# Channel sums moved from VectorE to TensorE, pooled stores to the sync queue, and a new order of the pooling, gate and attention steps

## The diff under test

The sum over channels is no longer taken from the transposes by VectorE. TensorE multiplies `mixed` with a matrix of ones that marks the strips, in four matmuls of 256 columns on four groups of 32 output columns, and VectorE copies the result (128x256, of which 16 lanes are used) to SBUF. The statistics that are transposed are the maxima alone, 32 columns in place of 64. Maxima and sums of a tile are stored by two DMAs from the sync queue in place of one from ScalarE's queue; the loads of the taps are split in halves, each behind the stores it needs. The gate's arguments are made two tiles ahead, and the gate one tile ahead. Both parts of the mix follow each other on TensorE; the transposes and sums of a tile come last in its step. The attention of a tile comes six steps after its mix in place of eight, and what follows it moves likewise. The scratch of the first norm's statistics lies in the taps' buffer.

```diff
-STATS = ROWS * 2 * CH
+STATS = ROWS * CH
...
-LAG_TR = 1
-LAG_STAT = 2
-RAMP = 7
-LAG_ATT = 8
-LAG_SIG = LAG_ATT + 1
+LAG_STAT = 1
+LAG_ATT = 6
 LAG_MULT = LAG_ATT + 1
-LAG_ADD = LAG_ATT + 3
-STEPS = TILES + LAG_ADD
+LAG_ADD = LAG_ATT + 2
+LAG_SQ = LAG_ATT + 3
+RAMP = LAG_ATT - 1
+AHEAD = 2
+STEPS = TILES + LAG_SQ + 1
 PART_N = TILES * N
-LAG_STORE = 9
-LAG_LOAD = 12
+LAG_STORE = 8
+LAG_LOAD = 11
 PACE = 6, 5
-LAST_ATTS = TILES - 7
+LAST_ATTS = TILES - LAG_ATT
...
-        ps_parx, ps_pary = ps[:, 7, 256:260], ps[:, 7, 260:266]
-        ps_st = ps[0:STATS, 7, 0:P]
+        ps_sum = ps[:, 7, 0:HW2]
+        ps_st = ps[0:STATS, 7, HW2:HW2 + P]
+        ps_parx, ps_pary = ps[:, 7, 384:388], ps[:, 7, 388:394]
...
-        bnx = sb("bnx", [P, TILES, 2, 6])
+        sumT = sb("sumT", [P, 3, HW2])
+        bnx = arena[:, MRING * N:MRING * N + TILES * 12].rearrange("p (t r k) -> p t r k", t=TILES, r=2)
...
-        def pooled_rows(k):
-            return bass.AP(pooled_d.tensor, (k * ROWS + 3) * 2 * SROW + 3, [[SROW, 2 * ROWS], [1, W]])
+        def max_rows(k):
+            return bass.AP(pooled_d.tensor, (k * ROWS + 3) * 2 * SROW + 3, [[2 * SROW, ROWS], [1, W]])
+        def sum_rows(k):
+            return bass.AP(pooled_d.tensor, ((k * ROWS + 3) * 2 + 1) * SROW + 3,
+                           [[P, CH], [2 * SROW, ROWS], [1, P]])
...
-        def store_pooled(eng, n):
-            eng.dma_start(pooled_rows(n), statT[:, n % 3, :]).then_inc(pooled_out[n % 3], 16)
+        def pooled_there(eng, n):
+            eng.wait_ge(pooled_out[n % 3], 32 * (n // 3 + 1))
...
-            def load_taps(n):
+            def store_pooled(n):
+                if n == 0:
+                    sp.wait_ge(zeroed, 16 * -(-2 * SH // P))
+                sp.wait_ge(statT_done, n + 1)
+                sp.dma_start(max_rows(n), statT[:, n % 3, :]).then_inc(pooled_out[n % 3], 16)
+                sp.wait_ge(sumT_done, n + 1)
+                sp.dma_start(sum_rows(n), sumT[0:P:8, n % 3, :]).then_inc(pooled_out[n % 3], 16)
+            def load_taps(n, half):
                 slot = im_slot(n)
-                if n // 2 >= IMRING:
+                if half == 0 and n // 2 >= IMRING:
                     sp.wait_ge(att_done, 2 * (n // 2 - IMRING) + 2)
-                for s in range(SUB):
-                    tile = min(n + s // 2, TILES - 1)
-                    if s % 2 == 0:
-                        sp.wait_ge(pooled_out[tile % 3], 16 * (tile // 3 + 1))
+                pooled_there(sp, min(n + half, TILES - 1))
+                for s in range(2 * half, 2 * half + 2):
                     sp.dma_start(im[im_lanes(n), slot, s, :], taps(n, s)).then_inc(im_in[slot], 16)
...
-            for step in range(TILES + 2):
-                taps_first = step >= TILES - 4
-                if taps_first and step < TILES + 2:
-                    load_taps(step - 2)
+            for step in range(TILES + 1):
+                if step < TILES:
+                    store_pooled(step)
+                if 0 <= step - 2:
+                    load_taps(step - 2, 1)
+                if 0 <= step - 1:
+                    load_taps(step - 1, 0)
                 for n in range(STORED):
                     if paced(LAG_STORE, n) == step:
                         store_y(n)
                     if paced(LAG_LOAD, n) == step:
                         load_x(n + RESIDENT)
-                if step >= 2 and not taps_first:
-                    load_taps(step - 2)
+            load_taps(TILES - 1, 1)
...
-            for step in range(EARLY, STEPS):
-                if step < TILES:
-                    wait_garg(pool, step)
+            for step in range(EARLY - AHEAD, STEPS):
+                if step + AHEAD < TILES:
+                    wait_garg(pool, step + AHEAD)
+                if step + AHEAD + 1 < TILES:
+                    rows_sum(step + AHEAD + 1)
...
-                    act.wait_ge(pooled_out[n % 3], 16 * (n // 3))
+                    pooled_there(act, n - 3)
                 act.activation(statT[:, n % 3, :], ps_st, ACT.Copy).then_inc(statT_done, 1)
-                act.wait_ge(statT_done, n + 1)
-                if n == 0:
-                    act.wait_ge(zeroed, 16 * -(-2 * SH // P))
-                store_pooled(act, n)
+            def gate(n):
+                wait_garg(act, n)
+                if n >= 1:
+                    act.wait_ge(prod_done, n)
+                act.activation(ps_gate.rearrange("p (j t) -> p j t", t=2),
+                               garg(n).rearrange("p (j t) -> p j t", t=1).broadcast_to([P, HW2, 2]),
+                               ACT.Sigmoid,
+                               bias=px[:, 7:8], scale=px[:, 6:7]).then_inc(gate_done, 1)
             act.wait_ge(x_ready, 1)
-            for step in range(STEPS + 1):
-                n = step - LAG_TR
+            gate(0)
+            for step in range(STEPS):
+                if step + 1 < TILES:
+                    gate(step + 1)
+                n = step
                 if 0 <= n < TILES:
                     act.wait_ge(mix_done, n + 1)
                         lanes = slice(64 * c, 64 * c + 64)
                         act.activation(mixed[64 - 64 * c:128 - 64 * c, n % MRING, W:N], mix_banks(n)[lanes, 1, :],
                                        ACT.Identity, bias=px[lanes, 9:10]).then_inc(mixed_done, 1)
-                n = step
-                if n < TILES:
-                    wait_garg(act, n)
-                    if n >= 1:
-                        act.wait_ge(prod_done, n)
-                    act.activation(ps_gate.rearrange("p (j t) -> p j t", t=2),
-                                   garg(n).rearrange("p (j t) -> p j t", t=1).broadcast_to([P, HW2, 2]),
-                                   ACT.Sigmoid,
-                                   bias=px[:, 7:8], scale=px[:, 6:7]).then_inc(gate_done, 1)
-                n = step - LAG_STAT - 1
-                if 0 <= n < TILES - 1:
+                n = step - LAG_STAT
+                if 0 <= n < TILES:
                     pooled(n)
-                n = step - LAG_SIG
+                n = step - LAG_ATT
                 if 0 <= n < TILES:
                     act.wait_ge(att_done, n + 1)
                     att = att_banks(n).rearrange("p a n -> p (a n)")
                     act.activation(att, att, ACT.Sigmoid, bias=attb[:, :]).then_inc(sig_done, 1)
-                if step == TILES + 1:
-                    pooled(TILES - 1)
-                n = step - LAG_ADD
+                n = step - LAG_SQ
                 if 0 <= n < TILES:
                     wait_y(act, n)
...
-                n = step - LAG_TR
-                if 0 <= n < TILES:
-                    if n >= 1:
-                        pe.wait_ge(stat_done, n)
-                    for b in range(2 * CH):
-                        if b % CH == 0:
-                            pe.wait_ge(mixed_done, 3 * n + (1 if b == 0 else 3))
-                        last = pe.transpose(ps_tr[:, b // CH, b % CH * P:b % CH * P + P],
-                                            mixed[:, n % MRING, b * P:(b + 1) * P], ident[:, :])
-                    last.then_inc(tr_done, 1)
-                n = step
-                if n < TILES:
                     pe.wait_ge(prod_done, n + 1)
                     for h in range(2):
                         for c in range(2):
                             last = mix_half(n, 0, h, c, prod[:, n % 2, :])
                     last.then_inc(mix_done, 1)
-                n = step - LAG_STAT
-                if 0 <= n < TILES:
-                    pe.wait_ge(stat_done, n + 1)
-                    if n >= 1:
-                        pe.wait_ge(statT_done, n)
-                    pe.transpose(ps_st, stat[:, n % 2, :], ident[:, :]).then_inc(st_done, 1)
                 n = step - LAG_ATT
                 if 0 <= n < TILES:
                     slot = im_slot(n)
                                                  im[lanes, slot, s, part * SHIFTS:part * SHIFTS + W],
                                                  start=part == 0, stop=part == PARTS - 1)
                     last.then_inc(att_done, 1)
+                n = step - LAG_STAT
+                if 0 <= n < TILES:
+                    pe.wait_ge(stat_done, n + 1)
+                    pe.wait_ge(sumT_done, n + 1)
+                    if n >= 1:
+                        pe.wait_ge(statT_done, n)
+                    pe.transpose(ps_st, stat[:, n % 2, :], ident[:, :]).then_inc(st_done, 1)
+                n = step
+                if n < TILES:
+                    if n >= 1:
+                        pe.wait_ge(stat_done, n)
+                    for b in range(2 * CH):
+                        if b % CH == 0:
+                            pe.wait_ge(mixed_done, 3 * n + (1 if b == 0 else 3))
+                        last = pe.transpose(ps_tr[:, b // CH, b % CH * P:b % CH * P + P],
+                                            mixed[:, n % MRING, b * P:(b + 1) * P], ident[:, :])
```

(74 more changed lines are left out.)

## What the kernel has to compute

```python
x1 = gn(x)                                    # group norm, 16 groups
m, a  = max2x2(x1), mean2x2(x1)
gate  = sigmoid((m + a) * mlp_w + 2 * mlp_b)  # one per 2x2 block, repeated over it
fs    = conv1x1(concat([x1 * gate, x1]), conv_w) + conv_b
cm, ca = max(fs, over channels), mean(fs, over channels)
att   = conv7x7(concat([cm, ca]), convout_w) + convout_b
y     = x + sigmoid(att) * fs
out   = y + conv3x3(gn(y), weight) + bias
```

## The kernel as it stood

| what | value |
|---|---|
| time, median of 2 runs | 851.05 us (846.93 to 855.16) |
| the profiled execution | 847.09 us, span 845.3 us (832.2 to 845.3 over the cores) |
| TensorE matmul | 626.3 us, 74% |
| VectorE | 624.4 us, 74% |
| ScalarE | 416.1 us, 49% |
| GpSimd | 253.6 us, 30% |
| granted TensorE clock, mean over each core | 0.977 to 0.982 |

### One profiled run, no edit

The page is one execution under the profiler, slowest core; times in us unless marked ns, Lnnn a source line. Parts: engine busy times, 40 slices in busy tenths (PEclk is TensorE's granted clock), DMA queues, the critical chain, the costliest instruction groups (busy, mean ns, idle before and its releaser), DMA issues.

```text
span 845.3 us, 21498 instructions; the slowest of 8 cores (832.2 to 845.3 us)
## 1 busy us (share of the span) xinstructions
PE 626.3 (74%) x8908; PEld 247.0 (29%) x8908; DVE 624.4 (74%) x895; ACT 416.1 (49%) x568; POOL 253.6 (30%) x156
## 2 busy tenths in 40 slices
PE   0000086688888888888888888679999999999992
PEld 0000032222232232223223223123444443444441
DVE  4588985889999999999999999675534534534432
ACT  0000014558888888888888888661222222222221
POOL 0001621115665666666566566300000000000000
PEclk9999999889999999999999999999999999999997
DMA  8999940314788878888787864410789789677467
GB/s 253 300 324 337 332 162 2 96 43 131 187 242 229 233 196 238 206 243 227 214 249 222 227 193 132 112 46 2 205 278 307 235 256 316 198 228 160 102 133 168
DMA packets 65836, 168.31 MB, mean 199 GB/s; under 512 B 12608, under 2 KB 16960, under 8 KB 65740
## 3 DMA queue, kind: packets, MB, share of 16 engines
q1 hardware_dynamic: 58076, 162.52, 66.3%
q10 hardware_dynamic: 7664, 4.42, 1.9%
HBM read 108.65 MB, written 58.25 MB: 197 GB/s over the span
## 4 chain that ended last, share of the span: by engine, by line
DVE 38%; PE 33%; issue 14%; DMA 8%; ACT 4%; SPq 2%; DVEq 0%; ACTq 0%
PE ps L772 27%; DMA xt<-x_dram 8%; DVE stat L987 8%; DVE prod L996 8%; DVE arena L1007 6%; DVE vmax L858 4%; DVE bnx L917 3%; PE ps L645 2%; DVE hmax L873 2%; DVE hsum L866 2%; PE ps L667 2%; PE ps L730 2%; DVE arena L1089 1%; ACT arena L585 1%; DVE stat L988 1%
## 5 line engine op out<-in xcount | busy, mean ns | idle before, releaser
L512 POOL TENSOR_TENSOR xt<-xt,arena 128x1024 f32<-128x1024 f32 x56 | 158.0, 2822 | 132.9 <-DVE hmax L877 126.9
L730 PE MATMUL ps<-arena,att_s 64*32 64x512 f32 x2048 | 127.5, 609 | 10.7 <-DVE arena L1007 8.7
L772 PE MATMUL ps<-xt,c_in 32*64 32x512 f32 (+1 forms) x2048 | 117.8, 593 | 5.4 <-DVE arena L1089 3.3
L645 PE MATMUL ps<-zeros,ident 128*128 128x512 f32 x52 | 26.7, 659 | 110.6 <-DVE bnx L917 107.9
L635 ACT ACTIVATE arena<-ps 128x1024 f32<-128x1024 f32 x32 | 38.4, 1200 | 135.4 <-PE ps L772 134.9
L692 PE MATMUL ps<-ident,arena 128*128 128x128 f32 x512 | 71.6, 283 | 43.2 <-DVE stat L988 41.7
L917 DVE BATCH_NORM_STATS2 bnx<-xt 128x6 f32<-128x512 f32 x128 | 80.5, 684 | 28.2 <-DMA xt<-x_dram 27.6
L996 DVE SCALAR_TENSOR_TENSOR prod<-xt,px,ps 128x1024 f32<-128x1024 f32 x64 | 81.5, 1273 | 15.0 <-ACT ps L595 14.8
L607 ACT ACTIVATE ps<-ps,attb 128x1024 f32<-128x1024 f32 x64 | 69.6, 1087 | 44.3 <-ACT statT L564 34.2
L461 POOL TENSOR_TENSOR vsum<-xt 128x512 f32<-128x512 f32 x59 | 75.4, 1279 | 50.1 <-DVE hmax L877 50.1
L585 ACT ACTIVATE arena<-ps,px 64x512 f32<-64x512 f32 x128 | 87.4, 683 | 3.2
(11 more groups left out here) (123 smaller groups left out, 659.5 us busy)
## 6 DMA issues: line engine op xcount, KB each, us to landing
xt<-x_dram SPq DMA_DIRECT2D x103, 512.0 KB, 17.3
arena<-pooled_scratch SPq DMA_DIRECT2D x256, 129.0 KB, 4.0
out_dram<-arena SPq DMA_DIRECT2D x64, 512.0 KB, 7.1
y_scratch<-xt SPq DMA_DIRECT2D x39, 512.0 KB, 7.1
xt<-y_scratch SPq DMA_DIRECT2D x39, 512.0 KB, 7.1
pooled_scratch<-zeros ACTq DMA_DIRECT2D x8, 260.0 KB
pooled_scratch<-statT ACTq DMA_DIRECT2D x64, 32.0 KB, 4.0
att_w<-att_wt_dram SPq DMA_DIRECT2D x12, 1.8 KB
```

The source lines that it names most:

```text
L512: pool.tensor_tensor(*y_terms(n), ALU.add).then_inc(y_done, 1)
L730: last = pe.matmul(att_banks(n)[s * C:(s + 1) * C, tile, :], att_s[lanes, n % 2, part, :], im[lanes, slot, s, part * SHIFTS:part * SHIFTS ...
L772: return pe.matmul(ps[out_lanes, bank, :].rearrange("p (t j) -> p t j", t=2)[:, :, to], weights, operand(kind, tile, 2, row, lanes, at), s ...
```

## Timing with the edit

| | before | after |
|---|---|---|
| median time | 847.98 us (845.63 to 857.98, 10 runs) | 812.18 us (807.13 to 830.43, 11 runs) |
| the profiled execution | 847.09 us, span 845.3 us | 812.26 us, span 810.5 us |
| TensorE matmul | 626.3 us, 74% | 646.3 us, 80% |
| VectorE | 624.4 us, 74% | 590.7 us, 73% |
| ScalarE | 416.1 us, 49% | 414.7 us, 51% |

The account below looks back on a forecast made before the run. The prediction took VectorE to bound the stage of 64 tiles before and TensorE after. 20 us from steady steps and 4 us from the tail gave 851 - 24 = 827 us; it predicted 828 us, range 804 to 850.

Parts of the forecast that it names:

- steady steps shorter by 0.35 us: Stage of 64 tiles: some 56 full steps at 0.35 us less each make 20 us.
- VectorE bounds the stage before, and loses one reduction against a copy of 0.42 us, 0.8 us in all: Stage of 64 tiles: VectorE, busy 59.07 of 60 us, swaps a 1.22 us reduction for a 0.42 us copy.
- The step forecast for VectorE, 5.6 us: Stage of 64 tiles: VectorE then needs about 6.4 - 0.8 = 5.6 us a tile.
- TensorE becomes the bound, at 6.0 to 6.1 us: Stage of 64 tiles: TensorE goes from 5.3 to about 5.8 us, plus waits, about 6.0 to 6.1 us a step.
- The four sums run at once and cost about 0.5 us: TensorE, each tile: four 256-column matmuls on separate column groups take two rounds, about 0.5 us; one after the other, 2 us.
- The tail is shorter by two attentions, 4 us: Tail: two tiles less of attention stand there, some 2 us each, 4 us in all.
- Waits for taps could make it slower, to 875 us in all: Sync queue, lag 6: TensorE waits for taps, step about 6.8 us, some 875 us; slower by over 2% given 0.10.
- The prediction gave ScalarE hardly more room before: Stage of 64 tiles: ScalarE idles 0.62 us behind each statT copy while that tile's store is issued from its queue.

## Review

### Why the prediction was right in direction and where its sum missed

The forecast was 828 us, with 804 to 850 us as range: 20 us from steady steps shorter by 0.35 us and 4 us from a shorter tail. It started from 851 us, the median of the first two runs. Measured were 812.18 against 847.98 us, a ratio of 0.957 (0.9541 to 0.9598), 11.8 us more gain than the 24. A step is the time from one tile's gated product to the next, in tiles 10 to 62 of stage 2. **The main cause is that one reduction of 1.13 us a tile left VectorE, which set the step before and still sets it: the step fell from 6.40 to 5.92 us, 24.4 us over 52 steps.** With the reduction back on VectorE (and so one store a tile), and the new order, lag and queue kept, the step was 6.40 us again; with the sums and stores moved but the old order and lag kept, it was 5.92 us. The forecast step of 6.0 to 6.1 us lies near 5.92 by luck: it named the wrong engine, put TensorE's need too high, and left out the wait that held VectorE above its 5.6 us.

- *VectorE bounds the stage before, and loses one reduction against a copy of 0.42 us, 0.8 us in all.* Right: 1.13 less 0.33 us from start to start. The step forecast for VectorE, 5.6 us, left out that VectorE's vertical maximum for the gate (128x512, both inputs in SBUF) now falls beside an instruction of GpSimd: it took 0.99 us in place of 0.69. With GpSimd's addition halved it took 0.68 us, and the median step was 5.60 us, the very number; all the work of TensorE was still in that kernel.
- *TensorE becomes the bound, at 6.0 to 6.1 us.* This step failed. With the sums left out of TensorE the median step stayed 5.91 us. The error was to take TensorE's need from its busy share, 6.4 x 49.88 / 60 = 5.3 us, and to add the sums and 0.2 to 0.3 us of waits. What it needs shows after a wait, when its queue is full; these are TensorE's rows in the kernel after (core 2, start us, length us), one round from attention to attention:

```profile
437.03 1.95 PE L722 MATMUL ps<-arena,att_s 64*32 64x512 f32 x32 [1.99 <-DMA arena<-pooled_scratch]
...
438.91 0.28 PE L734 MATMUL ps<-ident,stat 128*32 128x128 f32 x1
439.03 1.04 PE L743 MATMUL ps<-ident,arena 128*128 128x128 f32 x8
...
440.00 0.64 PE L754 MATMUL ps<-arena,strips 128*32 128x256 f32 x8
...
440.57 1.09 PE L680 MATMUL ps<-xt,mix_s 64*64 64x512 f32 x8
...
441.48 1.04 PE L680 MATMUL ps<-prod,mix_s 64*64 64x512 f32 x8
...
442.44 1.95 PE L722 MATMUL ps<-arena,att_s 64*32 64x512 f32 x32
```

  437.03 to 442.44 us is 5.41 us with the sums in it, 0.5 us under VectorE's 5.92 (and so some 4.8 us without them, not 5.3); the lengths of the rows overlap, so that a busy share of 57 in 60 us still holds that slack.
- *The four sums run at once and cost about 0.5 us.* Right: 440.00 to 440.57 us in the rows above, 0.57 us. The Trainium skill, "TensorE: Matmul & The Clock Gate", Part 3 on packing small matmuls, says that matmuls whose outputs lie in different groups of 32 PSUM partitions run concurrently. The trace agrees: the eight transposes of 128 columns, with 128 output rows each, took 0.97 us from start to start, and at that rate, by an estimate, the eight records of 256 columns of the sums would take 1.9 us.
- *The tail is shorter by two attentions, 4 us.* Mis-sized: from the gated product of tile 62 to the first product of stage 3 it was 54.2 us and became 44.8, 9.4 us less. The count was right and the 2 us for each too small, since TensorE waits between the last attentions. On core 2 of the kernel before ten attentions were left, in 38.2 us; in the changed kernel eight, in 27.6 us. One of the waits in the kernel before:

```profile
536.32 3.54 PE L730 MATMUL ps<-arena,att_s 64*32 64x512 f32 x32 [3.56 <-DVE arena L1007]
```

  The gain goes with the new order and lag: with the sums back on VectorE and the new order and lag the tail was 44.0 us, with the sums moved and the old order and lag 53.3 us. With the new order and the attention eight steps behind its mix again, in place of six, it was 55.5 us, which points to the lag, in a run whose queue was behind. The first ten tiles, which the sum left out, gave 2.4 us, and stage 3 took 2.6 us more.
- *Waits for taps could make it slower, to 875 us in all.* This is the cost that did not come at its size: the median step has none of it. Single steps do, of up to 10.2 us on the core whose weight loads waited up to 5.1 us for taps: the mean step is 5.91 to 6.04 us over the eight cores, so that the worst core lost about 6 us to its long steps. It is near, though: with GpSimd's addition halved the mean step was 5.75 to 5.87 us with a median of 5.60. With the attention eight steps behind its mix in the new order, where VectorE waited for the stores of pooled rows, the kernel was 8.9% slower than before.
- Not tried: the new sums with the stores left on ScalarE's queue. The prediction gave ScalarE hardly more room before, because it stood idle 0.62 us behind each store; whether the store had to leave its queue is therefore not shown. With the sums on VectorE the store's move gave the step nothing (6.40 us).

### What to carry to other kernels

A busy share near 100% names a suspect, not the bound: take an engine's need from a stretch where it catches up after a wait, start to start, and compare. When a step gets shorter, look at which instructions of other engines will now fall beside each other; here 0.32 us of a possible 0.80 us a step went to a neighbour on GpSimd. A store that shares an in-order queue with loads waiting for a buffer is bound to the order and lag of those loads, so lag, order and queue have to be looked at together: with the stores on ScalarE's queue 98.8 us of such waits in 280 us cost nothing, and with them on the sync queue, in the new order, 81.5 us came with mean steps of 7.6 us.

### What the runs showed of the hardware

- A VectorE instruction with both inputs in SBUF is held up by a GpSimd instruction that reads SBUF, while reductions from PSUM and products with an input in PSUM beside it keep their length (1.22 and 1.27 us before and after). In the kernel after, the vertical maximum for the gate started on VectorE at 341.70 us, GpSimd's addition ended at 342.16 us, and the maximum ended at 342.70 us. With the sums moved in the old order, it started at 344.20 us, GpSimd's row sum ended at 344.59, and the maximum ended at 345.13 us. In both, its end lies 0.54 us after GpSimd's recorded end, against a length of 0.68 us when undisturbed: as if it did its work after GpSimd's reading was done. The Trainium skill, "SBUF — State Buffer", "Who interferes with whom", says that a VectorE instruction with two SBUF inputs contends with a GpSimd instruction that reads SBUF, and calls the shared port pair an exclusive lock. Both runs agree with that to within 0.14 us.
- Four of the experiments ran on a chip with a lower mean granted TensorE clock, 0.92 to 0.93 on core 2 in place of 0.98. In stage 2 the granted clock hardly differed (0.99 to 1.00 on both chips, core 2, 200 to 480 us), and the median steps were the same to 0.01 us (6.40 and 5.91 to 5.92). It differed in stage 3, where TensorE is busy some 91% of the time or more: at 0.83 to 0.84 in place of 0.97 the stage took 289 to 293 us in place of 271 to 273 on core 2.
